# One program block in place of two: the last group's routing between the first expert tiles, and a tile table built in two parts

### What does this kernel compute?

```python
# x: (64, 64, 256) f32, 64 items of 64 tokens: 4096 tokens of 256 features
# layer 0, an adapter for each item
hidden = gelu(einsum('bsd,ad->bsa', x, down_W) + down_b)          # 256 -> 64
hidden = einsum('bsa,boa->bso', hidden, expert_W[id]) + expert_b[id] + domain_emb[id]
x = layernorm(einsum('bsa,da->bsd', hidden, up_W) + up_b + x) * gamma + beta
# layer 1, a mixture of 8 experts, two for each token
h = layernorm(x) * ln_g + ln_b
h = (h - h.mean(1)) * rsqrt(h.var(1) + 1e-8)                      # over the item's 64 tokens
h = h * softplus(gamma[subject]) + beta[subject]
probs = softmax(h @ router_w)                                     # 8 experts
gates, idx = top_k(probs, 2); gates = gates / gates.sum()
y = sum over the two experts e of gate_e * (relu(h @ w1[e] + b1[e]) @ w2[e] + b2[e])   # 256 -> 1024 -> 256
return x + y
```

### What was edited?

The two blocks become one. Before the first expert tile, VectorE makes a table of 20 whole tiles from the counts of the first seven groups, taking only tiles that those groups fill. The first tiles are loaded when the rows of the seven groups have landed. The logits, choices and row scatter of the eighth group are placed between the first expert tiles, and its logits and ranks use other PSUM banks. The counts of all groups then give a second table, of 12 whole tiles and the 7 of 128 rows, built on VectorE behind tiles 2 and 3. The queues' tails are filled from one DMA queue, SyncE's, between the loads of tiles 9 and 10; before, two queues shared this work. The buffers of the expert tiles lie over those of the dense part. `tile_table` is as before but for its scratch space, and the functions of a tile (`load`, `layer_in`, `layer_out`, `bias_relu`, `split`, `gates`, `add_bias`, `times_gate`, `add_rows`) moved without a change.

```diff
-CUTS = [8, 3, 3, 3, 3, 3, 3, 3, 3, 0]
-assert sum(CUTS) == CHUNKS and len(CUTS) == GROUPS + 2
+CUTS = [8, 3, 3, 3, 3, 3, 3, 3, 3]
+assert sum(CUTS) == CHUNKS and len(CUTS) == GROUPS + 1
+EARLY = 20
+assert EARLY * SLOTS <= 2 * (TOKENS - GROUP) - EXPERTS * (SLOTS - 1) and EARLY % 2 == 0
...
-        dense(nc, sem, locals())
-        experts(nc, sem, locals())
-
-
-def dense(nc, sem, env):
+        program(nc, sem, locals())
+
+
+def program(nc, sem, env):
...
-        act = sb("act", [A, GROUP])
-        dom = sb("dom", [A + 1, GROUP])
+        act_all = sb("act", [P, GROUP])
+        dom_all = sb("dom", [P, GROUP])
+        act, dom = act_all[0:A], dom_all[0:A + 1]
...
+        G = EARLY * EXPERTS
+        tabs = dom_all[:, :]
...
+        def ps_lg(i):
+            return banks[:, 6 if i.g < GROUPS - 1 else 4, 0:GT * EXPERTS].rearrange("p (t e) -> p t e", e=EXPERTS)
+
...
+        def ps_rank(i):
+            return banks[:, 7 if i.g < GROUPS - 1 else 4, 0:GT * EXPERTS].rearrange("p (t e) -> p t e", e=EXPERTS)
+
+        def ps_count(k):
+            return banks[:, 6 if k == 0 else 5, 0:EXPERTS]
 
...
 
-            for i in range(GROUPS + 2):
+            for i in range(GROUPS + 1):
...
+        def fill_queues(eng):
+
+            with eng.Fori(0, EXPERTS) as e:
                 count = eng.value_load(counts[0:1, bass.ds(e, 1)], min_val=0, max_val=TOKENS)
                 eng.dma_start(queues[bass.ds(e * QUEUE + count, SLOTS)].rearrange("(s p) d -> p s d", p=P),
                               bcast(pad_row[:].bitcast(U32), 1, [P, SUB, ROW // 2])).then_inc(filled, 16)
+
+        b2 = rb[:].rearrange("p a t d -> p (a t d)")
+        rT = nb[:].rearrange("p t d -> p (t d)").bitcast(F16).rearrange("p (a n) -> p a n", a=2)
+        hid = xb[:].rearrange("p a t d -> p (a t d)").rearrange("p (c s) -> p c s", s=SLOTS)
+        split_room = stage[:].rearrange("p a n -> p (a n)").bitcast(F16).rearrange("p (v a c s) -> p v a c s", v=2, a=2, s=SLOTS)
+        hid_high, hid_low = split_room[:, 0], split_room[:, 1]
+        yb = act_all[:].rearrange("p (s d) -> p s d", d=D)
+        yg = xT[:].rearrange("p c n -> p (c n)").rearrange("p (a s d) -> p a s d", a=2, d=D)
...
-                sp.wait_ge(counts_known, 1)
-                fill_queues(sp, 0)
...
+                sp.wait_ge(early_known, 1)
+                for par in range(2):
+                    sp.wait_ge(scattered[par], (GROUPS // 2 - par) * GT * 2 * 16)
+                sp.wait_ge(nT_done, GROUPS * DC)
+                load(tile(0))
+                load(tile(1))
                 for par in range(2):
                     sp.wait_ge(x1_stored[par], GROUPS // 2 * 16)
-                sp.wait_ge(spare_stored, 16)
+                sp.wait_ge(n_ready, GROUPS)
+                sp.dma_start(b2, spread(exp_b2, P)).then_inc(b2_loaded, 16)
+                load(tile(2))
+                load(tile(3))
+                with sp.Fori(2, EARLY // 4) as h:
+                    load(Tile(h, 0))
+                    load(Tile(h, 1))
+                sp.wait_ge(counts_known, 1)
+                fill_queues(sp)
+                with sp.Fori(EARLY // 4, EARLY // 2) as h:
+                    load(Tile(h, 0))
+                    load(Tile(h, 1))
+                sp.wait_ge(late_known, 1)
+                for par in range(2):
+                    sp.wait_ge(scattered[par], GROUPS // 2 * GT * 2 * 16)
                 sp.wait_ge(filled, (EXPERTS + 1) * 16)
+                with sp.Fori(EARLY // 2, WHOLE // 2) as h:
+                    load(Tile(h, 0))
+                    load(Tile(h, 1))
+                with sp.Fori(WHOLE // 2, TILES // 2) as h:
+                    load(half_tile(h, 0))
+                    load(half_tile(h, 1))
+                load(half_tile(TILES // 2, 0))
...
-                scatter(At(GROUPS // 2, -1), SENDS)
+
...
+                scatter(group_before, SENDS)
+                item_rstd(last_group)
+                scatter(last_group, SENDS)
+                for par in range(2):
+                    pool.wait_ge(x1_stored[par], GROUPS // 2 * 16)
+                pool.wait_ge(spare_stored, 16)
+                for g in range(4):
+                    add_rows(tile(g))
+                with pool.Fori(2, WHOLE // 2) as h:
+                    add_rows(Tile(h, 0))
+                    add_rows(Tile(h, 1))
+                with pool.Fori(WHOLE // 2, TILES // 2) as h:
+                    add_rows(half_tile(h, 0))
+                    add_rows(half_tile(h, 1))
+                add_rows(half_tile(TILES // 2, 0))
                 for par in range(2):
                     pool.wait_ge(scattered[par], GROUPS // 2 * GT * 2 * 16)
+                pool.wait_ge(filled, (EXPERTS + 1) * 16)
+                pool.wait_ge(added, (WHOLE * SUB + HALF) * 16)
...
+                    if i.g == LAST:
+                        pe.wait_ge(low_ready, i.g)
...
+                    if i.g == LAST:
+                        pe.wait_ge(logits_copied, i.g + 1)
...
-                    nc.tensor.matmul(ps_rank, earlier16[:], chosen[:], start=True, stop=False)
+                    if i.g == LAST:
+                        pe.wait_ge(low_ready, i.g + 1)
+                    nc.tensor.matmul(ps_rank(i), earlier16[:], chosen[:], start=True, stop=False)
...
-                pe.wait_ge(sum_ready, GROUPS)
-                for t in range(GT):
-                    last = nc.tensor.matmul(banks[:, 6, 0:EXPERTS], ones16[:], chosen_sum[:, t, :],
-                                            start=(t == 0), stop=(t == GT - 1))
-                last.then_inc(counted, 1)
...
+                count(0, LAST)
+                pe.wait_ge(early_known, 1)
+                pe.wait_ge(w_low_ready, CHUNKS)
+                pe.wait_ge(hT_ready, GROUPS * DC)
+                pe.wait_ge(centred_ready, GROUPS * GT)
+                layer_in(tile(0))
+                route_and_back(last_group)
+                layer_in(tile(1))
+                rank(last_group)
+                layer_out(tile(0))
+                layer_in(tile(2))
+                count(1, GROUPS)
+                layer_out(tile(1))
+                layer_in(tile(3))
+                layer_out(tile(2))
+                with pe.Fori(2, EARLY // 2) as h:
+                    for c in (0, 1):
+                        layer_in(Tile(h, c))
+                        layer_out(Tile(h, c - 1))
+                pe.wait_ge(late_known, 1)
+                with pe.Fori(EARLY // 2, WHOLE // 2) as h:
...
-                sc.wait_ge(counts_known, 1)
-                fill_queues(sc, 1)
...
+                item_norm(last_group)
+                sc.wait_ge(early_known, 1)
+                first_layer(tile(0))
+                logits(last_group)
+                high(last_group)
+                first_layer(tile(1))
+                times_gate(tile(0))
+                first_layer(tile(2))
+                times_gate(tile(1))
+                first_layer(tile(3))
+                times_gate(tile(2))
+                with sc.Fori(2, EARLY // 2) as h:
+                    for c in (0, 1):
+                        first_layer(Tile(h, c))
+                        times_gate(Tile(h, c - 1))
+                sc.wait_ge(late_known, 1)
+                with sc.Fori(EARLY // 2, WHOLE // 2) as h:
+                    for c in (0, 1):
+                        first_layer(Tile(h, c))
...
+                def early_table():
+
+                    full_tiles(0)
+                    link(V.tensor_tensor_scan(first, q, zeros[:, 0:EXPERTS], 0.0, ALU.add, ALU.add))
+                    link(V.tensor_tensor(first, first, q, ALU.subtract))
+                    link(V.tensor_scalar(room, first, -1.0, float(EARLY), ALU.mult, ALU.add))
+                    link(V.scalar_tensor_tensor(early, room, 0.0, q, ALU.max, ALU.min))
+                    tile_table(early, 0, EARLY, SLOTS, queue_start[:]).then_inc(early_known, 1)
+                    dve.wait_ge(early_known, 1)
+
+                def late_tiles():
+
+                    full_tiles(1)
+                    V.tensor_copy(counts[:], count[0:1]).then_inc(counts_known, 1)
+                    link(V.scalar_tensor_tensor(rest, q, -float(SLOTS), count, ALU.mult, ALU.add))
+                    big, small = parts[:, EXPERTS:2 * EXPERTS], parts[:, 2 * EXPERTS:3 * EXPERTS]
+                    link(V.tensor_scalar(big, rest, float(P), None, ALU.is_gt))
+                    link(V.scalar_tensor_tensor(small, rest, 0.0, big, ALU.is_gt, ALU.subtract))
+                    link(V.tensor_tensor_scan(scanned, parts, zeros[:], 0.0, ALU.add, ALU.add))
+                    link(V.tensor_tensor(scanned, scanned, parts, ALU.subtract))
+                    link(V.scalar_tensor_tensor(taken[:, big_small], scanned[:, big_small], float(WHOLE), parts[:, big_small],
+                                                ALU.is_lt, ALU.mult))
+                    link(V.tensor_tensor(whole, q, taken[:, EXPERTS:2 * EXPERTS], ALU.add))
```

(176 more changed lines are left out.)

304 lines of the change are left out of this document (75 added, 229 removed).

### Where does the old version spend its time?

The page is one execution under the profiler, slowest core; times in us unless marked ns, Lnnn a source line. Parts: engine busy times, 40 slices in busy tenths (PEclk is TensorE's granted clock), DMA queues, the critical chain, the costliest instruction groups (busy, mean ns, idle before and its releaser), DMA issues.

```text
span 640.2 us, 15839 instructions
## 1 busy us (share of the span) xinstructions
PE 542.2 (85%) x4370; PEld 461.7 (72%) x4371; DVE 402.6 (63%) x1431; ACT 278.0 (43%) x628; POOL 247.6 (39%) x208
## 2 busy tenths in 40 slices
PE   5986878888814308999999999999999999999992
PEld 4864665667614306888888888888888888888772
DVE  2566988998896534565656565656565655655571
ACT  2557656666643204343525343434434343434350
POOL 2010388778788520222323333323333323233221
PEclk8689778776865557999999999999999999999997
DMA  9363435565341244433333333333333424232321
GB/s 262 138 193 121 164 129 194 177 196 185 118 153 67 88 154 118 51 42 58 41 58 41 58 47 52 55 44 58 41 58 41 60 39 65 38 44 37 50 33 19
DMA packets 78082, 57.41 MB, mean 90 GB/s; under 512 B 51346, under 2 KB 71699, under 8 KB 77907
## 3 DMA queue, kind: packets, MB, share of 16 engines
q1 hardware_dynamic: 62610, 37.31, 21.4%
q0 software_dynamic: 13296, 17.83, 16.5%
q10 hardware_dynamic: 2146, 1.91, 1.2%
HBM read 23.18 MB, written 24.55 MB: 75 GB/s over the span
## 4 chain that ended last, share of the span: by engine, by line
PE 60%; DMA 1%; issue 1%; POOL 0%; ACT 0%; SPq 0%; DVE 0%; POOLq 0%; DVEq 0%
PE banks L1240 31%; PE banks L1256 29%; DMA out<-yg,token 1%; DMA rT<-queues 1%; POOL out L1205 0%; ACT yg L1304 0%; SPq L1177 0%; DVE yb L1373 0%; POOLq L1214 0%; DVEq L1373 0%; SPq L1179 0%; POOLq L84 0%
## 5 line engine op out<-in xcount | busy, mean ns | idle before, releaser
L1205 POOL DMA_INDIRECT out<-yg,token x71 | 117.0, 1648 | 287.3 <-ACT yg L1304 177.2
L1240 PE MATMUL banks<-rT,w_high 128*128 128x256 f16 (+1 forms) x1248 | 198.0, 266 | 23.9 <-DMA rT<-queues 23.4
L1240 PE MATMUL banks<-rT,w_low 128*128 128x256 f16 (+1 forms) x624 | 163.9, 265 | 0.0
L1256 PE MATMUL banks<-w_high,hid_high 128*128 x568 | 154.9, 273 | 0.8
L1256 PE MATMUL banks<-w_high,hid_low 128*128 x568 | 154.8, 273 | 0.0
L1256 PE MATMUL banks<-w_low,hid_high 128*128 x568 | 154.8, 273 | 0.0
L1288 ACT ACTIVATE hid<-banks,feat 128x256 f32<-128x256 f32 (+1 forms) x312 | 119.4, 455 | 65.6 <-PE banks L1240 52.9
L1240 PEld LDWEIGHTS banks<-rT,w_high 128*128 x1248 | 115.0, 98 | 43.0 <-issue 25.4
L1304 ACT ACTIVATE yg<-yb,gate 128x256 f32<-128x256 f32 x71 | 32.6, 501 | 186.0 <-DVE yb L1373 186.0
L1342 DVE TENSOR_TENSOR hid_low<-hid,hid_high 128x512 f16<-128x512 f32 (+1 forms) x156 | 101.1, 648 | 5.4
L1340 DVE CAST hid_high<-hid 128x512 f16<-128x512 f32 (+1 forms) x156 | 67.8, 434 | 45.4 <-issue 22.8
(11 more groups left out here) (179 smaller groups left out, 613.0 us busy)
## 6 DMA issues: line engine op xcount, KB each, us to landing
stage<-expert_w SPq DMA_DIRECT2D x32, 512.0 KB
xb<-x SPq DMA_DIRECT2D x8, 512.0 KB
out<-rb SPq DMA_DIRECT2D x8, 512.0 KB, 3.2
queues<-pad_row SPq DMA_DIRECT2D x5, 260.0 KB
out<-yg,token POOLq DMA_INDIRECT x71, 3.8
queues<-pad_row ACTq DMA_DIRECT2D x4, 260.0 KB
queues<-h_rows,slot POOLq DMA_INDIRECT x64
b<-exp_b SPq DMA_DIRECT2D x1, 1024.0 KB, 5.1
```

The source lines that it names most:

```text
L1205: nc.gpsimd.indirect_dma_start(out=out, out_offset=bass.IndirectOffsetOnAxis(ap=token[:, i.par, s:s + 1], axis=0), in_=yg[:, i.par, s, :], ...
L1240: last = nc.tensor.matmul(ps_in(i, c), w[:, at], features(i)[:, v, k, :], start=(n == 0), stop=(n == 3 * DC - 1))
L1256: last = nc.tensor.matmul(ps_out(i.par)[:, s, :], v[:, i.par, c, s * P:(s + 1) * P], w[:, at], start=(n == 0), stop=(n == 3 * FC - 1))
```

### What were the times without the change?

| | |
|---|---|
| median of the timed runs | 640.93 us |
| profiled execution, its own time / its span | 642.02 us / 640.2 us |
| TensorE busy, whole span | 542.2 us (85%) |
| VectorE / ScalarE / GpSimd busy | 402.6 / 278.0 / 247.6 us |
| TensorE busy in 220 to 240 us of the span | 0.00 us |
| granted TensorE clock in 180 to 240 us, in 250 to 600 us | 0.50 to 0.51, 1.00 |
| in 300 to 340 us: TensorE / VectorE / ScalarE / GpSimd busy | 40.00 / 23.10 / 16.03 / 12.98 us |
| one row addition: GpSimd busy, issue to landing | 1.65 us, 3.8 us |
| chain that ended last, by line | matmuls of the two expert layers 31% and 29% |

### What did the forecast say?

The prediction took TensorE to bound the kernel from 243 us on, busy 40.00 of every 40 us at clock 1.00. Sum: 640.9 - 24 (earlier start) + 5 (routing) + 1.5 (unhidden work) = 623.4 us; predicted 623, range 617 to 630.

### Faster or slower?

Change in run time: -1.5%.

The changed kernel took 631.52 us (median of 4 runs, 628.11 to 632.53) against 640.82 us for the kernel before in the same comparison: a ratio of 0.9853, with a 95% interval of 0.9806 to 0.9901. It is faster, by 9.3 us where 17.5 were forecast, and its median lies outside the range of 617 to 630. The profiled execution was the fastest of the four: 628.11 us, span 626.2 us.

The account below looks back on a forecast made before the run.

Parts of the forecast that it names:

- The start of the first tile: First expert tile, from 242.91 us to about 219, needing only group seven's scatters and the early table: 24 us sooner.
- The estimate for the landing: Group seven's scatters, before tile 0's load: about 2.5 us to land after the scatters end near 212.4.
- The routing put into TensorE's stream: Eighth group's logits and transposes, a 0.5 us wait for copied logits, 1.0 for ranks and counts: 5 us back.
- the two first layers: First layers of tiles 0 and 1 on TensorE: clock still rises in the first tile, so they keep 13.53 us.
- VectorE's extra work: Some 14.5 us more during five tiles (routing 4, late tables 10.5), mostly hidden; 1.5 us allowed, including delayed row additions.
- The step that failed: SyncE's queue between tiles 9 and 10: fills take about 17.5 us, loads run some 23 ahead; no cost summed.
- gates of tile 2: GpSimd's scatters (10 us) delay the first row additions, so these gates wait some 8 us, mostly hidden.
- The strongest way to the other side: VectorE's 14.5 us and 8 us addition wait reach TensorE, fills delay a load 5 us: about 650 us; slower: 0.04.

### Why the prediction had the direction right and the size wrong

**The main cause.** The change brings the first expert tile forward by 27.2 us (from 242.91 to 215.69 us of the span) and gives back 4 us of routing in TensorE's stream. That would be worth some 23 us in the profiled execution; its span fell by only 14.0. Of the 9 us missing, 8.7 lie in one place: TensorE stood idle for 6.3 us before tile 10, and its first layer then ran at a lower clock, 7.61 us in place of 5.24. The cause was SyncE, which had to issue eight padding fills in a row (12.87 us) ahead of tile 10's load, and started them late, since the row additions were behind. With the fills spread, one behind the load of each of tiles 10 to 17, the kernel took 621.3 us where the changed one beside it took 631.9 (ratios to the kernel before 0.971 and 0.985, with intervals that do not touch). With the fills left in their row, but the additions no longer behind, it took 620.8 us, and the idle time was gone too.

**The start of the first tile: right, a little undersized.** The forecast was 24 us sooner, from group seven's scatters ending near 212.4, 2.5 us to land after that, and the load. The measured gain was 27.2 us; in the seven profiled executions of the changed kernel and its variants the start lay between 215.46 and 217.79, so 25 to 27 us sooner. The scatters began at 200.1 in place of 202.4 and ended at 209.9. The estimate for the landing was 1 us too long: the last scatter landed 2.43 us from the start of its issue, that is 1.5 us from its end, and not 2.5. In the kernel before, 9.1 us lie between the last entry of the table (230.38) and the issue of tile 0's load (239.53), across the change of blocks; how much of the gain comes from joining the blocks and how much from the early table no run measured.

**The routing put into TensorE's stream: right in size, with one cost left out.** 5 us were forecast. Logits, the wait of 1.0 us for their copy, and transposes took 3.8 us, ranks 0.2 and counts under 0.1. The forecast kept the two first layers at 13.53 us. They took 13.19 in this execution, but in five of the seven profiled ones the layer behind the routing ran in part at the low clock, and took 6.91 us in place of 5.24.

**VectorE's extra work: nearly hidden from TensorE itself, as forecast, but not free.** The forecast allowed 1.5 us; TensorE waited 0.2 us for a split. The work of VectorE reached it by another way: the late tables, 6.6 us from 265.9 to 272.5, delayed the gated rows of tile 3 and with them GpSimd's additions.

**The step that failed: "the padding fills occupy SyncE for about 17.5 us, against some 23 us that its loads run ahead".** From this the forecast put no late load of tile 10 into its sum. The fills were shorter than that, 12.9 us. The lead was the error. It was counted, it seems, from the moment when tile 9's rows are asked for (300.2 us, 22.5 us ahead of tile 10's need at 322.7). But tile 9's fields go out on the same queue, wait for the gates of tile 7, and these wait for the row additions of tile 5, so the fills began at 310.3, with 12.4 us left. From the first fill to tile 10's first matmul it takes 12.9 us of fills, 1.4 us of SyncE's work ahead of the load, and 4.4 us from the load's issue to the matmul: 18.7 us, and the difference is the gap of 6.3.

The trace of the kernel before shows the same path, where the additions were not behind (SyncE's timeline; L1179 loads rows, L1183 fields):

```profile
319.45 1.26 SPq L1179 DMA_TRANSPOSE rT<-queues  x1
325.84 0.38 SPq L1183 DMA_DIRECT2D fields<-queues  x1
```

These are tile 9's, and tile 10's first matmul came at 345.5. So the lead behind the fields was 19.7 us, and 17.5 us of fills with a load of over 3 us behind them did not fit into it even by the forecast's own figures. In the kernel whose additions were no longer behind (the scatters put between them, the late tables moved behind tile 9) the lead was again 19.7 us; the fills began 1.6 us into it, and the 18.1 us that were left were just what fills and load took.

**The size behind it: additions catch up only slowly.** The prediction saw that gates of tile 2 would wait for the additions (8 us; 5.4 measured), and held that such a delay is mostly absorbed. But each addition waits for the one before to land, as in the kernel before (4.8 us from start to start, 263.41 to 268.20), so that two take 9 to 10 us of a tile's 10.48 and a delay shrinks by 0.5 to 1.5 us a tile. At the additions of tile 5, and by them at the fields of tile 9, it was still there. Two things fed it: the eighth group's eight scatters, which stood ahead of the first addition, and the late tables. With the scatters put between the additions a gap of 3.7 us was left (626.4 us), with the tables moved behind tile 9 one of 3.0 us in the profiled execution (623.4 us as the median, 619.9 to 627.0). Both together left none, with the fills where they were (620.8 us).

**What the transfer itself costs: no wait of TensorE here.** With the fills spread, the same 260 KB each moved beside the loads without a wait. A fill's own issue slice is 0.4 us of SyncE's queue, and it landed 2.4 us after issue; in the row of eight, a fill came every 1.6 to 2.1 us. Between two issue slices lie 1.2 to 1.7 us of SyncE's other work, of which the line that loads the queue's count (L364) takes 0.4 to 0.9. The Trainium skill, in "Perfetto Trace Analysis", section "DMA Instruction — HWDGE (DVE, Sync)", says that the profiled slice of such a DMA is the issuing side's work and leaves out the movement of the data; the 0.4 us slice beside 2.4 us to landing agrees.

**The strongest way to the other side**, that VectorE's work, the additions and the fills together make the kernel slower (650 us), did not come true. Its three parts were those that met at tile 10, and its 5 us for a delayed load was close to the 6.3 of the gap; the forecast named this cost and left it out of its sum.

**What stays open.** Executions of the changed kernel differ by up to 5.5 us (627.55 to 633.06). Between its two profiled executions, 1.65 us come from the first tile's start, 1.67 from tile 1's first layer and 0.7 from the gap and the layer behind it. Why the start differs was not settled. No run measured the early start without the eighth group's routing moved, so what each brings and costs is told apart by the trace alone.

### What carries over to other kernels?

Issues that go in a row on one queue delay every later load on that queue by their sum, so put bulk work there in single pieces, each behind the load of a tile. To find how far a loader runs ahead, follow every wait in its queue, not only that of the load itself: here a small load of fields, waiting for gates, set it. A serial chain that fills 90% of a period works off only about a tenth of a period of delay in each period, and off the critical path it can carry one for many tiles to where something else depends on it.

### What did the runs show of the hardware?

TensorE's granted clock fell again right after it had risen. Behind the eighth group's logits (16 matmuls of 8 columns, 1.85 us) and an idle time of 1.0 us, the first layer of tile 1 took 5.24 us in two profiled executions and 6.91 us in five. In one of the five the mean granted clock was 0.75 from 230 to 235 us:

```profile
225.00:230.00 5.00, 3.97 (x34) 0.91 0.28 53
230.00:235.00 5.00, 5.00 (x36) 0.75 0.00 0
235.00:240.00 5.00, 5.00 (x54) 1.00 0.26 57
```

The columns are the window, its length, TensorE busy us (matmuls), granted clock, DMA share and GB/s, of the changed kernel run again. TensorE was busy for the whole of the second window and did 36 matmuls in it, against 54 in the next. Likewise the gap before tile 10 cost more than its length: behind gaps of 3.0 to 6.6 us the layer took 6.90 to 8.29 us in place of 5.24. In the changed kernel the granted clock was 1.00 from 320 to 325 us and 0.65 from 330 to 335, where TensorE was busy throughout. The two levels are 1.00 (2.4 GHz) and 0.50 (1.2 GHz); the values between are means over a window with both.
